# Selective-scan gate and ternary feed-forward layer on eight cores: order of the first loads, of the convolution taps, and of the set-up work on GpSimd, VectorE and TensorE

## The diff under test

Seven things are changed, all ahead of the loop or in its first steps:

- The load of the ternary weights (1 MB) and that of the gate's rows (1 MB) are issued only after the remaining input weights have landed.
- The taps go tile by tile on VectorE, and ScalarE's `silu_u` follows each tile; `absolute` comes later, all four `sign` come last.
- `masked_ident` and `diag_d` are made by GpSimd and not by VectorE.
- `neg_mean_w` is one column for each tile, made once for all four, and broadcast as the matmul's operand; it was four 128x128 tiles.
- GpSimd makes diagonals 0 to 2 ahead of the first drive (it made 0 and 1 there and 2 behind the first drive); the gate's 1/std stands behind the third drive (it stood behind the first).
- All four tiles of the gate's statistics stand ahead of du's first part; the fourth stood behind it.
- Of the turning of the ternary weights one and a half tiles stand ahead of `turn_du` (two and a half before), the rest behind pairs 1, 2, 3 and 5. Seven filling matmuls, not four, stand between x_proj and x_dbl.

```diff
-RSTD_AT = 1
+RSTD_AT = 3
-WARM_UP, KEEP_WARM = 6, 4
+WARM_UP, KEEP_WARM, WARM_TO_X_DBL = 6, 4, 7
-ACT_FIRST = {"own_delta": 1, "seed": 2, "ternary": {7: 2, 10: 3}}
+ACT_FIRST = {"own_delta": 1, "seed": 2, "ternary": {3: 1, 7: 2, 11: 3}}
-PE_FIRST = {"ternary": {2: (2, (2, 3)), 5: (3, (0, 1, 2, 3))}}
+PE_FIRST = {"ternary": {1: (1, (2, 3)), 2: (2, (0, 1)), 3: (2, (2, 3)), 5: (3, (0, 1, 2, 3))}}
+TAP_ORDER = ((0, 1), (0, 2), (0, 3), (1, 1), (1, 2), (1, 3), (2, 1), (2, 2), (3, 1), (2, 3), (3, 2), (3, 3))
-        neg_mean_w = sb("neg_mean_w", [P, ET, P])
+        neg_mean_w = sb("neg_mean_w", [P, ET])
-        ternary_banks = [start[:], decay[:, 0, :]] + [y_sum[:]] * 2
+        ternary_banks = [start[:]] + [y_sum[:]] * (ET - 1)
...
             sp.dma_start(w_dt[2 * DS:, :], w_dt_h).then_inc(ld_w_dt, 16)
+            sp.wait_ge(ld_w_rest, 16)
             sp.dma_start(w_ff[:], w_ffn.rearrange("(e p) i -> p e i", p=P)).then_inc(ld_ff, 16)
             sp.dma_start(gate[:], rows.rearrange("(e p) l -> p e l", p=P)).then_inc(ld_rows, 16)
...
+            pool.wait_ge(ld_small, 16)
+            pool.tensor_scalar(masked_ident[:], ident, mask[:, 0:1], None, ALU.mult).then_inc(s_mask, 1)
             for e in range(ET):
-                pool.wait_ge(s_ternary, e + 1)
-                pool.tensor_scalar(neg_mean_w[:, e, :], ones[:, 0:P], row_sum[:, e:e + 1], -1.0 / DI, ALU.mult,
-                                   ALU.mult).then_inc(s_neg_mean, 1)
+                pool.tensor_scalar(diag_d[:, e, :], ident, d_skip[:, e:e + 1], None, ALU.mult).then_inc(s_diag_d, 1)
+            pool.wait_ge(s_ternary, ET)
+            pool.tensor_scalar(neg_mean_w[:], row_sum[:], -1.0 / DI, None, ALU.mult).then_inc(s_neg_mean, 1)
             pool.wait_ge(s_b_copied, 1)
             pool.wait_ge(s_mask, 1)
-            diagonal(0)
-            diagonal(1)
+            for g in range(NG - 1):
+                diagonal(g)
             for group in range(GROUPS + WEIGHT_LAG):
                 if group == RSTD_AT:
-                    diagonal(2)
                     gate_rstd()
...
-            for e in range(ET - 1):
-                tap(e)
+            tap(0)
+            tap(1)
+            silu_u(0)
+            tap(2)
+            silu_u(1)
+            tap(3)
             absolute(0)
-            tap(ET - 1)
-            silu_u(0)
-            for e in range(1, ET):
-                absolute(e)
-            silu_u(1)
+            absolute(1)
             silu_u(2)
-            sign(0)
+            absolute(2)
             silu_u(3)
-            for e in range(1, ET):
+            absolute(3)
+            for e in range(ET):
                 sign(e)
...
-            for k in range(2):
-                copy_ternary(k)
+            copy_ternary(0)
...
-                if k == ET - 1:
+                if k > 1 and blocks[0] == 0:
                     pe.wait_ge(s_ternary_copied, k)
...
-                        pe.wait_ge(s_neg_mean, e + 1)
-                    last = pe.matmul(turned, neg_mean_w[:, e, :], ident, start=False, stop=True)
+                        pe.wait_ge(s_neg_mean, 1)
+                    last = pe.matmul(turned, neg_mean_w[:, e:e + 1].broadcast_to([P, P]), ident, start=False, stop=True)
...
-            keep_warm(y_sum, KEEP_WARM)
+            keep_warm(y_sum, WARM_TO_X_DBL)
...
             turn_ternary(0, range(ET))
-            turn_ternary(1, range(ET))
-            turn_ternary(2, (0, 1))
+            turn_ternary(1, (0, 1))
             turn_du(0)
...
-            for turn in range(ET + DC - 2):
-                for e in range(ET):
-                    k = turn - e + 1
-                    if 1 <= k < DC:
-                        add_tap(e, k)
-            dve.wait_ge(ld_small, 16)
-            dve.tensor_scalar(masked_ident[:], ident, mask[:, 0:1], None, ALU.mult).then_inc(s_mask, 1)
-            for e in range(ET):
-                dve.tensor_scalar(diag_d[:, e, :], ident, d_skip[:, e:e + 1], None, ALU.mult).then_inc(s_diag_d, 1)
+            for e, k in TAP_ORDER:
+                add_tap(e, k)
...
-            gate_moments(range(ET - 1))
+            gate_moments(range(ET))
...
-            gate_moments([ET - 1])
```

## The computation

```python
# x: (4, 512, 512), ctx: (4, 512, 256); DI=512, DS=16 states, DC=4 taps, DR=16
xc    = causal_conv4(in_proj_w @ ctx) + conv_b          # (4, 512, L)
u     = silu(xc)
x_dbl = x_proj_w @ u                                    # dt_lo, B, C
delta = softplus(dt_proj_w @ dt_lo + dt_proj_b)
A     = -exp(A_log)
# per step t:  state = state * exp(delta*A) + delta*u*B ;  y = sum_n state*C
y     = (y + D * u) * silu(layernorm(x))
x     = x + y
# feed-forward: q = ternary(w), threshold 0.7 * mean|w| of the row
out   = x + layernorm(x) @ q.T + bias
```

## The kernel as it stood

| | before |
|---|---|
| time, median of 3 runs | 129.59 us (129.55 to 129.81) |
| profiled execution, its own time | 129.25 us |
| span of its slowest core (core 2) | 127.5 us |
| spans of the 8 cores | 122.3 to 127.5 us |
| mean granted TensorE clock by core | 0.923 to 0.972 |
| DVE busy | 105.5 us (83%) |
| PE busy | 103.0 us (81%) |
| ACT busy | 85.4 us (67%) |
| POOL busy | 82.7 us (65%) |

### Its profile

How to read it: one execution, slowest core, us unless ns; L and a number is a source line. 1 busy time by engine, 2 the same in 40 slices (tenths; PEclk the granted TensorE clock), 3 DMA queues, 4 the chain that set the end, 5 groups by cost and what they waited for, 6 DMA issues and landing times. The chain is left out here.

```text
span 127.5 us, 1542 instructions; the slowest of 8 cores (122.3 to 127.5 us)
## 1 busy us (share of the span) xinstructions
PE 103.0 (81%) x414; PEld 71.6 (56%) x414; DVE 105.5 (83%) x275; ACT 85.4 (67%) x197; POOL 82.7 (65%) x52
## 2 busy tenths in 40 slices
PE   6937989998897437899958999986799899699540
PEld 6503454477656425686835786864578678475210
DVE  2040399989969499979879999999999999999992
ACT  4020389996999708999997999980999897201030
POOL 0000000694398999999986999996999985475030
PEclk9996899999999995589997799999999999999998
DMA  4989700028999984000000000000000000000004
GB/s 129 174 196 303 244 18 0 0 28 111 282 163 234 418 225 123 0 0 0 5 0 0 0 3 0 0 3 0 0 0 3 5 0 3 0 0 0 0 0 165
DMA packets 3947, 9.03 MB, mean 71 GB/s; under 512 B 305, under 2 KB 1233, under 8 KB 3938
## 3 DMA queue, kind: packets, MB, share of 16 engines
q1 hardware_dynamic: 3938, 8.93, 27.5%
HBM read 8.37 MB, written 0.56 MB: 70 GB/s over the span
## 5 line engine op out<-in xcount | busy, mean ns | idle before, releaser
L624 PE MATMUL early_drive<-diag_b,duT 128*128 128x256 f32 x128 | 36.4, 412 | 12.0 <-DVE early_decay L803 10.0
L325 POOL TENSOR_TENSOR drive<-du,b_rows 128x1024 f32<-128x1024 f32 x16 | 38.6, 2428 | 4.8 <-DMA b_rows<-bc_scratch 3.8
L624 PEld LDWEIGHTS early_drive<-diag_b,duT 128*128 128x128 f32 x128 | 24.7, 202 | 19.9 <-DVE early_decay L803 9.8
L454 ACT ACTIVATE early_decay<-reach,a_pos 128x256 f32<-128x256 f32 x64 | 31.5, 495 | 0.0
L468 ACT ACTIVATE decay<-own_delta,a_pos 128x256 f32<-128x256 f32 x64 | 29.4, 462 | 2.3 <-DVE weighted L824 1.7
L338 POOL TENSOR_TENSOR weighted<-weighted,c_rows 128x1024 f32<-128x1024 f32 x12 | 28.3, 2358 | 3.9 <-DVE weighted L824 3.8
L644 PE MATMUL y_sum<-weighted,small 128*128 128x256 f32 x112 | 29.7, 392 | 0.0
L824 DVE TENSOR_TENSOR_SCAN weighted<-decay,drive 128x512 f32<-128x512 f32 x24 | 29.2, 1217 | 0.0
L803 DVE SCALAR_TENSOR_TENSOR early_decay<-early_decay,early_drive 128x256 f32<-128x256 f32 x64 | 25.6, 411 | 2.2 <-PE early_drive L624 1.1
L644 PEld LDWEIGHTS y_sum<-weighted,small 128*128 128x128 f32 x112 | 21.7, 197 | 5.4 <-issue 1.7
L375 POOL TENSOR_SCALAR neg_mean_w<-ones,row_sum 128x128 f32<-128x128 f32 x4 | 2.7, 688 | 23.1 <-DVE abs_w L913 23.1
(11 more groups left out here) (119 smaller groups left out, 145.3 us busy)
## 6 DMA issues: line engine op xcount, KB each, us to landing
b_rows<-bc_scratch SPq DMA_DIRECT2D x4, 512.0 KB, 11.8
c_rows<-bc_scratch SPq DMA_DIRECT2D x4, 512.0 KB, 14.8
w_ff<-in_w_ffn SPq DMA_DIRECT2D x1, 1024.0 KB, 10.8
gate<-in_rows SPq DMA_DIRECT2D x1, 1024.0 KB, 13.3
w_and_ctx<-in_w_and_ctx SPq DMA_DIRECT2D x2, 320.0 KB, 3.4
x1T<-in_xT SPq DMA_DIRECT2D x1, 512.0 KB, 18.5
out<-x1b SPq DMA_DIRECT2D x2, 256.0 KB, 2.1
w_and_ctx<-in_w_and_ctx SPq DMA_DIRECT2D x1, 384.0 KB, 8.1
```

Source lines behind the costliest of these rows:

```text
L325: pool.tensor_tensor(drive[:, group % DRIVE_RING], du[:, et % 2, BEFORE:].unsqueeze(1).broadcast_to([P, GN, OWN]), b_rows[:, g * GN:(g + 1 ...
L454: act.activation(early_decay[:, k % EARLY_RING, :], reach[:, et % 2, :], ACT.Exp, scale=a_pos[:, et, n:n + 1]).then_inc(s_early_decay, 1)
L624: last = pe.matmul(early_drive[:, pair % 2, c * PN * P:(c + 1) * PN * P], duT[:, et % 2, c, :], diag_b[:, g, c, j:j + PN, :].rearrange("p ...
```

## On the chip

The edit saved 3.1% of the run time.

The changed kernel takes 125.55 us (median, 125.31 to 125.72) where the kernel before took 129.57 us in the same comparison: ratio 0.9693, 95% interval 0.9671 to 0.9716. The profiled execution took 125.31 us; its slowest core is core 3, with a span of 123.5 us, and the eight spans lie between 121.3 and 123.5 us, 2.2 us apart where they were 5.2 us apart. Ratios and intervals leave out executions in a slower state, in which the cores of one die show a lower granted clock.

The account below looks back on a forecast made before the run. The prediction took the serial set-up up to x_dbl and GpSimd's work between the first two drives as bounds. It summed 2.5 + 1.8 = 4.3, less 0.3 for ternary turns, to 4.0 us gained: 125.6 us, range 123.6 to 127.9.

Parts of the forecast that it names:

- What bounds the kernel: Start of the kernel: serial set-up up to x_dbl, and GpSimd's work between the first drive's end and the second's start.
- Input weights about 2 us sooner: Set-up: with the two 1 MB loads held back, the remaining input weights land about 2 us sooner.
- Up to 1.6 us back from the slow clock: TensorE's next projections in the set-up: a shorter gap spares most of the slow clock, up to 1.6 us.
- x_dbl 2.5 us earlier: End of the set-up: weights and clock, against the signs now ahead of x_dbl, sum to 2.5 us earlier.
- one new sign: ScalarE ahead of x_dbl: all four signs stand there, about 2 us, of which one sign is new.
- its case of a slower kernel: Held loads delay abs, sign, silu and x_dbl, TensorE's clock falls in the loop: 130.2 us; slower had chance 0.05.
- GpSimd's order worth 1.8 us: Loop's first steps: second drive loses 3.9 us ahead of it, 1.9 return behind the third; 1.8 us in the sum.
- 1.77 us of VectorE's wait: Loop's first steps: VectorE's 1.77 us wait for the second drive is taken away by GpSimd's new order.
- ternary turns: Between the first early drives: turns of the ternary weights now placed there cost 0.3 us.
- The fourth tile of statistics ahead of du: Fourth tile of statistics, 0.9 us, moves from behind du to ahead of it, where it may cost 0.5 us.

## Looking back

### Why the prediction was right in its time and wrong on the way to x_dbl

**The main cause.** The kernel takes 125.55 us and not 129.57 because two things together bring x_dbl forward on the late cores: the 1 MB loads are held back, so the input weights are there at 7.75 to 8.62 us on every core (8.47 to 10.29 before), and ScalarE has its last tap and the first two silus ahead of its first operation on the held ternary weights. Neither is enough. With the hold taken out of the changed kernel it took 127.75 us (ratio to the kernel before 0.9955); with the hold alone put into the kernel before it took 129.43 us where that took 128.59; with just the first abs moved back ahead of the last tap the changed kernel took 127.63 us (ratio 0.9888). That order counts twice: ahead of taps and silus, abs keeps them waiting for its weights, and TensorE, idle for 2.7 to 3.7 us on the late cores with the hold alone, then runs x_proj or its filling at a slow clock (0.54). In the changed kernel TensorE's longest idle time there is 1.14 us, and x_proj runs at full clock. Shown is that each of the two is needed; the two together without the rest were not run. With the hold and only the first abs put behind the last tap the kernel took 128.61 us (0.996), with everything but GpSimd's order 126.33 us (0.9831): the silus ahead of abs, VectorE's order of taps and the small parts share the difference, untried apart. GpSimd's order is the second part: undone alone, the kernel took 126.33 us, ratio 0.9831 where the changed kernel has 0.9693. The two ratios were measured on different chips, so the part is 0.8 us by the times and 1.8 us by the ratios; in the traces x_dbl to second group is 0.9 to 1.6 us longer without it.

**What bounds the kernel: right.** The prediction said that the serial set-up up to x_dbl and GpSimd's work between the first two drives set the start of the loop. In both kernels and on all cores the time from the second group's start to the end is 83.6 to 84.1 us. So the span is the time of the second group's start plus a constant, and each us gained ahead of it reached the end.

**Input weights about 2 us sooner: right.** 1.9 us from slowest core to slowest core (10.29 to 8.43), and with the hold removed first use went back to 9.62 to 10.38 on four cores. The Trainium skill says in "DMA: Bandwidth & Descriptors", section "Queues, rings and completion order", that on each engine descriptors are consumed in ring order. By that alone, holding the later loads would give the earlier one nothing within a core; the runs show that it gives about 2 us on the late cores. Whether this comes from the other cores' loads or from what is in flight behind it in the same core, no run here tells apart.

**Up to 1.6 us back from the slow clock: right on some cores, missed on the one that sets the time.** On core 2 the eight projections went from 5.40 to 3.70 us, on core 5 from 6.25 to 3.70. On the core that now ends last they still take 5.40 us, at a granted clock of 0.57, though TensorE had stood only 0.43 us ahead of them and 1.16 us a little earlier; core 5 had 3.70 us behind idle times of 0.32 and 0.41. TensorE's timeline on core 5 of the changed kernel:

```profile
7.99 3.70 PE L591 MATMUL decay<-w_and_ctx 128*128 128x512 f32 x8 [0.41 <-DMA w_and_ctx<-in_w_and_ctx]
```

But core 2 kept 3.70 us behind 1.87 us of idle time, and core 0 of the kernel before even behind 3.61, so the length of the last gap doesn't decide it. The Trainium skill, "TensorE: Matmul & The Clock Gate", section "What's actually happening", has the array at 1.2 or 2.4 GHz by how busy it has been of late. The trace agrees on the two levels: on core 3 of the changed kernel the granted clock is 0.52 from 8.43 to 11.88 us and 1.00 from 12.00 to 15.30. Why one core drops and another doesn't stays open.

**x_dbl 2.5 us earlier: this step failed.** It came 1.38 us earlier from slowest to slowest core, and 1.10 us on the mean of the eight. The terms that the prediction named, 2 us from the weights and up to 1.6 from the clock less one new sign (0.5), would even give 3.1. On the core that ends last now the weights gave 1.86 us, the clock nothing, and the way from the end of the eight projections to x_dbl grew from 8.42 to 8.90 us.

The prediction had priced one new sign. But the last abs, too, now stands behind the last silu. ScalarE's timeline, on core 2 of the kernel before, with x_dbl's copy at 24.11 behind it:

```profile
22.03 0.62 ACT L411 ACTIVATE u<-conv 128x512 f32<-128x512 f32 x1
22.55 1.66 ACT L487 ACTIVATE sign_w<-w_ff 128x512 f32<-128x512 f32 x3
```

and on core 3 of the changed kernel, with the copy at 22.73:

```profile
19.50 0.63 ACT L414 ACTIVATE u<-conv 128x512 f32<-128x512 f32 x1 [0.20 <-DVE conv L749]
20.04 0.61 ACT L486 ACTIVATE abs_w<-w_ff 128x512 f32<-128x512 f32 x1
...
20.65 2.18 ACT L490 ACTIVATE sign_w<-w_ff 128x512 f32<-128x512 f32 x4
```

From the end of the last silu to x_dbl's copy it is 2.6 us on all eight cores, where it was 1.5: 1.1 us more, twice the price of the sign. x_proj ended 1.5 us ahead of the copy on core 3 (0.2 before on core 2), so this tail is ScalarE's alone. A kernel with the signs behind x_dbl was not run.

The prediction also counted no wait of ScalarE for the held weights, which it kept for its case of a slower kernel. ScalarE's timeline on core 5 of the changed kernel shows the wait:

```profile
13.71 0.76 ACT L409 ACTIVATE conv<-early_drive,small 128x512 f32<-128x512 f32 x1
16.59 0.63 ACT L486 ACTIVATE abs_w<-w_ff 128x512 f32<-128x512 f32 x1 [2.12 <-DMA w_ff<-in_w_ffn]
...
17.84 0.61 ACT L414 ACTIVATE u<-conv 128x512 f32<-128x512 f32 x1
```

Four cores wait 1.3 to 2.1 us there (0, 2, 5, 7), with the third silu behind it. Core 3 doesn't: its taps come later by the slow clock. On cores 1 and 4, whose input weights were early already, x_dbl gains only 0.2 us.

**GpSimd's order worth 1.8 us: right in kind, too small on the slowest core.** x_dbl to second group fell from 19.45 to 17.05 us there, by 2.40; on cores 1, 3, 4 and 7, which had 17.97 to 17.99, by 0.9. So the prediction's 1.77 us of VectorE's wait, read on core 2, is not what the order costs on an undisturbed core. The rest came from what the old order let through: on core 2 the first drive started 9.67 us after x_dbl and not 8.3, as the rows of B landed late. Now GpSimd goes from drive to drive, all cores have 17.04 to 17.09 us, and a late row of B is absorbed: on core 3 the first drive started 9.60 us after x_dbl, and the second group was not later for it. (It isn't always absorbed: with the first abs ahead of the last tap one core had 18.20.) The 0.6 us by which 2.40 exceeds 1.8, 0.2 us gained behind the second group and the 0.3 us that were taken off for ternary turns make up the 1.1 us missing at x_dbl. That the predicted 125.6 us met 125.55 is therefore luck: errors of opposite sign cancelled.

**The small terms.** The fourth tile of statistics ahead of du, which the prediction said may cost 0.5 us and left out of its sum, cost next to nothing: on core 3 the statistics end at 26.8 us, ScalarE's logarithm at 26.65, and the first step of softplus starts at 26.73. The ternary turns between the first early drives, priced at 0.3 us, can't be found as a loss: VectorE's wait for early drives grew from 1.1 to 2.1 us, but its wait for ScalarE's early decays, 1.0 us, went, and the time behind the second group didn't grow. That the turns cause the one or the other wasn't tried. VectorE's order of taps without ScalarE's wasn't tried either.

### What to carry to other kernels

When a load is held back for another's sake, follow every engine's order and ask what stands behind the first use of the held load: one abs put back ahead of one tap took more than half of the gain (ratio 0.9888 in place of 0.9693). A change of loads has to be judged on all cores, since the time is that of the slowest one and the gain lay in the spread of x_dbl (20.6 to 24.9 us before, 20.4 to 22.7 after). Parts of a change that depend on each other are found only by taking one out of the whole as well as by putting one in alone: the hold measured alone gave 129.43 us against 128.59 and looked worthless, and taken out it cost most of the gain (0.9955).

### What the hardware showed that was not expected

GpSimd's drive takes 2.36 us as a rule, but 3.47 us on core 2 of the kernel before, where VectorE's diagonal ran at the same time; the kernel with GpSimd's old order shows 3.43 us for the same pair. VectorE's timeline on core 2 of the kernel before, around that drive, which started at 33.78:

```profile
33.78 1.25 DVE L752 TENSOR_TENSOR diag_b<-masked_ident,b_turned 128x1024 f32<-128x1024 f32 x1
```

The drive is 1.1 us longer beside a VectorE instruction of 1.25 us, as if it had stood still for most of it. On the other seven cores of the kernel before the drive started first, and there VectorE is the one that stood: the drive took its usual 2.35 to 2.36 us, the diagonal ended 1.08 to 1.09 us behind it, whenever it had started, and so took 2.07 to 3.21 us. GpSimd's own next diagonal, which started meanwhile, took 2.88 us and not 1.89. On core 3:

```profile
30.67 2.36 POOL L325 TENSOR_TENSOR drive<-du,b_rows 128x1024 f32<-128x1024 f32 x1 [2.39 <-DVE du L785]
...
32.04 2.08 DVE L752 TENSOR_TENSOR diag_b<-masked_ident,b_turned 128x1024 f32<-128x1024 f32 x1
```

So in these rows the two engines took turns and didn't share: one of the two instructions ran at its own pace, and the other engine was held up. The Trainium skill, "GPSIMD Engine Reference", section "Specifications", has GpSimd's interfaces to SBUF shared with VectorE, with contention when VectorE reads two SBUF inputs; this diagonal reads two, and the traces agree. In the changed kernel the first drive of core 3 started 0.7 us after that diagonal, and two drives together took 5.07 us, 0.35 more than two at 2.36.
